# A decoder layer on one core: the first products in another order, two copies on ScalarE, and upper rows loaded from two queues

**Profiler page.** How to read it: one execution, slowest core, us unless ns; L and a number is a source line. 1 busy time by engine, 2 the same in 40 slices (tenths; PEclk the granted TensorE clock), 3 DMA queues, 4 the chain that set the end, 5 groups by cost and what they waited for, 6 DMA issues and landing times. The chain is left out here.

```text
span 580.9 us, 12795 instructions
## 1 busy us (share of the span) xinstructions
PE 541.5 (93%) x3908; PEld 470.3 (81%) x3908; DVE 363.9 (63%) x1194; ACT 315.5 (54%) x861; POOL 166.4 (29%) x269
## 2 busy tenths in 40 slices
PE   5999999999999999999998999999589999999970
PEld 3989899898998989999897566656359999999970
DVE  3365655656556475665667766787477566665775
ACT  4564454545546455454555878777343455555633
POOL 3411312113121231300346658540623111111222
PEclk9999999999999999999999999999799999999995
DMA  8630300303003030082000000020212454552434
GB/s 264 222 125 19 122 23 21 109 18 127 18 18 109 18 127 0 19 330 106 1 2 1 1 2 3 3 75 2 84 47 74 181 182 154 205 186 55 172 110 145
DMA packets 19973, 50.49 MB, mean 87 GB/s; under 512 B 3072, under 2 KB 9472, under 8 KB 17504
## 3 DMA queue, kind: packets, MB, share of 16 engines
q1 hardware_dynamic: 16112, 31.53, 16.1%
q10 hardware_dynamic: 1872, 12.85, 5.9%
q0 software_dynamic: 1952, 5.65, 2.7%
HBM read 35.85 MB, written 14.11 MB: 86 GB/s over the span
## 5 line engine op out<-in xcount | busy, mean ns | idle before, releaser
L1354 ACT ACTIVATE hT<-bank,b 128x128 f32<-128x128 f32 x152 | 53.5, 368 | 61.1 <-PE bank L970 57.3
L970 PE MATMUL bank<-xgT,w 128*128 128x128 f32 x608 | 71.7, 276 | 1.2 <-DVE xgT L1671 0.8
L970 PEld LDWEIGHTS bank<-xgT,w 128*128 128x128 f32 x608 | 69.6, 192 | 1.6 <-issue 1.1
L1105 ACT ACTIVATE Pr<-Sm,nmax 128x128 f32<-128x128 f32 x64 | 25.8, 402 | 70.6 <-DVE nmax L1417 70.5
L632 PE MATMUL bank<-xT_hi,wqk_hi 128*128 128x512 f32 x128 | 56.7, 443 | 6.8 <-DVE wqk_lo L1408 6.3
L1417 DVE CUSTOM_DVE_ANT_0 Sm<-bank,mask 128x128 f32<-128x128 f32 (+1 forms) x128 | 40.7, 356 | 30.2 <-PE bank L676 30.2
L1556 DVE TENSOR_REDUCE xnmax<-bank 128x2 f32<-128x512 f32 x64 | 43.5, 687 | 16.1 <-PE bank L834 15.4
L633 PE MATMUL bank<-xT_lo,wqk_hi 128*128 128x512 f32 x128 | 51.2, 400 | 0.0
L634 PE MATMUL bank<-xT_hi,wqk_lo 128*128 128x512 f32 x128 | 50.9, 398 | 0.0
L566 POOL DMA_INDIRECT y_rows<-ys,row_i x19 | 19.2, 1013 | 102.0 <-DVE ys L1702 102.0
L1215 ACT ACTIVATE xPT<-bank 128x512 f32<-128x512 f32 x64 | 37.7, 595 | 16.3 <-PE bank L855 14.9
(11 more groups left out here) (251 smaller groups left out, 1484.5 us busy)
## 6 DMA issues: line engine op xcount, KB each, us to landing
w<-in_w ACTq DMA_DIRECT2D x12, 1024.0 KB, 6.4
x_slots<-w SPq DMA_DIRECT2D x16, 516.0 KB, 5.0
w_raw<-in_w_attn SPq DMA_DIRECT2D x31, 256.0 KB, 3.5
w<-in_w SPq DMA_DIRECT2D x4, 1024.0 KB, 7.9
xg<-x_slots SPq DMA_DIRECT2D x18, 129.0 KB
acc<-in_x SPq DMA_DIRECT2D x1, 1024.0 KB, 9.3
ctxT<-in_ctxT SPq DMA_DIRECT2D x1, 1024.0 KB, 7.4
w_x<-in_w_x SPq DMA_DIRECT2D x1, 1024.0 KB, 8.1
```

The source lines that it names most:

```text
L970: last = mm(ps_h[f % 4][:, 0:P], w1[e % 2][:, c, f * P:(f + 1) * P], xgT[:, c, :], start=c == 0, stop=c == DC - 1)
L1354: A(hT[:, f, :], ps_h[f % 4][:, 0:P], ACT.Gelu_apprx_tanh, bias=b1[:, e, f:f + 1])\
```

**Starting point.**

| what | before |
|---|---|
| time, median of 3 runs | 586.09 us (585.25 to 586.59) |
| profiled execution, its own time | 582.91 us |
| profiled execution, span | 580.9 us |
| PE busy | 541.5 us (93%) |
| DVE busy | 363.9 us (63%) |
| ACT busy | 315.5 us (54%) |
| POOL busy | 166.4 us (29%) |

**Task.**

```python
k = jnp.einsum('ihd,bpd->biph', W_K, x)        # q and v likewise
attn = jax.nn.softmax(masked / jnp.sqrt(d_head), axis=-1)
z = jnp.einsum('biqp,biph->biqh', attn, v)
out = jnp.einsum('df,bqf->bqd', W_O, z_flat)
...
weights, selected = jax.lax.top_k(gate_probs, K)
h = jax.nn.gelu(jnp.einsum('nd,edf->enf', x, w1) + b1[:, None, :])
expert_out = jnp.einsum('enf,efd->end', h, w2) + b2[:, None, :]
out = jnp.einsum('ne,end->nd', comb, expert_out)
...
x = _layernorm(x + _L0_attn_ref(x, ...), axis=-1)
x = _layernorm(x + _L0_xattn_ref(x, ctx_2048, ...), axis=-1)
x = _layernorm(x + _L0_ffn_ref(x, ...), axis=-1)
```

**Change tried.** A new function `first_units` computes units 0 and 1 of the first head in turn, and each wait of TensorE stands ahead of the product that needs it. VectorE's first cast signals a semaphore of its own. ScalarE copies the transposed rows of the two static tiles into `xgT`, with a tiny Exp ahead of the first. The eight loads of upper rows are shared: the even ones are issued by SyncE, the odd ones by ScalarE.

```diff
@@ SyncE
-            for t in range(TT):
+            for t in range(0, TT, 2):
                 sp.dma_start(y_hi[:, t, :], y_pairs[:, t, 1, :]).then_inc(s[f"yhi_in{t}"], 16)
@@ TensorE
+            def first_units():
+
+                pe.wait_ge(s["x_hi_dve"], 1)
+                pe.wait_ge(s["w_hi_act"], 1)
+                for c in range(DC):
+                    if c == 1:
+                        pe.wait_ge(s["x_hi_act"], 1)
+                    for u in range(2):
+                        a = u * 256 + c * P
+                        out, hi, lo = ps_qk[u][:, :], wqk_hi[0][:, a:a + P], wqk_lo[0][:, a:a + P]
+                        mm(out, hi, xT_hi[:, c, 0:512], start=c == 0, stop=False)
+                        if u == 0:
+                            pe.wait_ge(s["x_split"], c + 1)
+                        mm(out, hi, xT_lo[:, c, 0:512], start=False, stop=False)
+                        if c == 0 and u == 0:
+                            pe.wait_ge(s["wqk_split"], 1)
+                        last = mm(out, lo, xT_hi[:, c, 0:512], start=False, stop=c == DC - 1)
+                        if c == DC - 1:
+                            last.then_inc(s["qk_done"], 1)
...
-            for u in range(4):
+            first_units()
+            for u in range(2, 4):
                 qk_unit(0, 0, u, fill=True)
@@ ScalarE
+            def xgt_evac(count_done):
+
+                act.wait_ge(s["xgt_done"], count_done)
+                A(xgT[:, :, :], bank[4][:, 0:D].rearrange("p (c n) -> p c n", c=DC), ACT.Copy)\
+                    .then_inc(s["xgt_ready"], 1)
+
+            A(warm_e[:, :], eps_rms[:, :], ACT.Exp)
+            xgt_evac(2)
             gate_exp()
...
             for e in range(EARLY):
+                if e >= 1:
+                    xgt_evac(e + 2)
                 gelus(e, e)
...
+            act.wait_ge(s["y_stored"], lo * 16)
+            act.nop(nofuse=True)
+            for t in range(1, TT, 2):
+                act.dma_start(y_hi[:, t, :], y_pairs[:, t, 1, :]).then_inc(s[f"yhi_in{t}"], 16)
@@ VectorE
-            chained(v.tensor_copy(xT_hi[:, 0, 0:512], xT_raw[:, 0, 0:512]))
+            v.tensor_copy(xT_hi[:, 0, 0:512], xT_raw[:, 0, 0:512]).then_inc(s["x_hi_dve"], 1)
+            dve.wait_ge(s["x_hi_dve"], 1)
             low_x(0, 0)
...
-            xgt_evac(2, take=False)
             slots(2)
...
                     rows_of(e, xg_s[:, e, D:W])
-                    xgt_evac(e + 3, take=False)
                     y_add(e, e)
```

More of the change, by code:

```diff
@@ L66, in build_decoder_layer @@
         warm = sb(ctx, "warm", [P, 1])
+        warm_e = sb(ctx, "warm_e", [P, 1])
         nt_a = sb(ctx, "nt_a", [P, TT])
@@ L214, in build_decoder_layer @@
         names = """x_in00 x_in01 x_in1 acc_in wqk_in0 wqk_in1 wv_in wo_in misc_in
-            x0_written slots_zeroed x_hi_act w_hi_act
+            x0_written slots_zeroed x_hi_dve x_hi_act w_hi_act
             zeroed ident_ready mask_ready x_split wqk_hi_ready wqk_split wv_hi_ready wv_split wo_hi_ready wo_split
@@ L1665, in rows_of, with xgt_evac @@
                                        op0=ALU.is_lt, op1=ALU.add).then_inc(s["rows_ready"], 1)
-            def xgt_evac(count_done, take=True):
+            def xgt_evac(count_done):
                 dve.wait_ge(s["xgt_done"], count_done)
-                if take:
-                    v.tensor_copy(token[:, :], xg[:, D:W]).then_inc(s["token_ready"], 1)
+                v.tensor_copy(token[:, :], xg[:, D:W]).then_inc(s["token_ready"], 1)
                 v.tensor_copy(xgT[:, :, :], bank[4][:, 0:D].rearrange("p (c n) -> p c n", c=DC))\
```

**Effect.** Run time stayed within half a per cent, down by 0.28%.

The changed kernel took 583.80 us (median of 21 runs), the kernel before 585.71 us (21 runs, timed in turn with it). The ratio is 0.9972, with a 95% interval of 0.9963 to 0.9981: 0.28% faster. One run of each (903.06 and 1860.37 us) was far slower than the rest and is left out of the ratio. The profiled execution of the changed kernel took 584.04 us with a span of 582.0 us, more than the 580.9 us of the one before.

The account below looks back on a forecast made before the run. TensorE was taken as the bound from the third sum through the attention stages (93% busy). The sum was 586.09 - 1.2 (start) - 0.1 (end), about 584.8 us, in a range of 583.9 to 586.0 us.

Parts of the forecast that it names:

- The start: First products of TensorE: start about 1.0 us earlier; third sum near 11.15 us, after ScalarE empties the first bank.
- The gain of 1.2 us: Start of the kernel: third sum near 11.15 us instead of 12.37 us, expected to reach the end.
- The strongest way to slower: Pause before third sum keeps TensorE slow for twelve products, costing 2.4 us, giving 587.3 us; slower by over 0.2%: 0.07.
- The middle: Start of expert layers: no gain from moving VectorE's copy (431.76 to 432.18 us), as the ranking product holds TensorE.
- The end: Last stage's loads: VectorE's 0.20 us wait for GpSimd's tile shrinks as the second queue brings it earlier; 0.1 to 0.2 us.
- That nothing else moves: Whole kernel: the forecast sum subtracts only 1.2 us at the start and 0.1 us at the end.

**Why the prediction came out in time but not in its parts.**

The part of the change that gains time is TensorE's earlier start, but most of the measured 0.28% did not come again. With the new order of the first products alone the kernel took 582.56 us against 584.13 us on one chip, ratio 0.9978 (0.9968 to 0.9988), and 583.33 us against 583.46 us on another, ratio 1.0005 (0.9983 to 1.0026). Both intervals hold a gain of 0.7 to 1.0 us, and the traces of the start, below, show 0.8 us. With all of the change but the new order the kernel took 584.96 us against 583.46 us, ratio 1.0017 (1.0003 to 1.0032). So the later parts cost, and the start pays for them.

The size of the outcome comes mostly from the kernel before. The whole change hardly moved over three timings (583.80, 583.58, 583.50 us), while the kernel before stood at 585.71 us in the first timing and at 583.74 and 584.13 us beside the two others. There the whole change measured 1.000 (0.9988 to 1.0013) and 0.9995 (0.9984 to 1.0007), clear of the first timing's interval. Of the 1.91 us of the first timing 0.16 and 0.63 us came again.

The prediction was 584.8 us in a range of 583.9 to 586.0 us against 586.09 us before, 0.22% faster. Against the kernel before of the same timing, 585.71 us, 583.80 us were measured, 0.28% faster. The size came out in part by luck; not every step did.

- **The start, that TensorE begins about 1.0 us earlier and that the third sum is then held near 11.15 us by ScalarE's copy: right.** The first product moved from 6.28 to 5.44 us, and the third sum began at 11.44 us, after that copy; in six traces with the new order it began between 10.90 and 11.54 us, although TensorE's clock rose anywhere between 8.6 and 11.4 us in them.
- **The gain of 1.2 us, taken as 12.37 us less 11.15 us: mis-sized, because the old time was one draw of a spread.** Three traces with the old order began the third sum at 12.37, 11.03 and 12.80 us, 12.07 us on average, against 11.24 us for the six of the new order; the first value product began at 14.95 us against 14.13 us on average. That is 0.8 us, from three draws that lie 2.2 us apart. What spreads the old order is mostly TensorE's clock: it makes its first sums at the lower level (512 columns in 0.43 us, 1.2 GHz), and the change to the higher one lay at 12.2, 9.8 and 13.8 us in these three traces, 3.4 to 7.6 us after the first product. The rest is when the second half of the first sum could begin, at 8.48, 8.08 and 8.79 us. With six products of constants, whose result is not used, put in front from 3.4 us on, the clock rose at 7.9 us, and the old order too measured 0.9979 (0.9961 to 0.9997).
  The Trainium skill ("TensorE: Matmul & The Clock Gate", section "Part 1: The HAM clock gate") says that the slower level is the state at rest, that activity lifts it, and that the point differs from run to run; the traces agree, with the 4 us between 9.8 and 13.8 us.
- **The strongest way to slower, that the pause ahead of the third sum would keep the slow pace and cost 2.4 us: it did not come.** (Added to the forecast it gives 587.2 us; the 587.3 us leave out the gain at the end.) The pause was 0.22 us in the first trace and up to 1.23 us in others, and from the second product behind it at the latest TensorE ran at the fast pace (0.40 us each instead of 0.63 us).
- **The middle, where nothing was to be gained because TensorE is held by the ranking product: the sum is right, the reading is not.** In the kernel before, the first expert product waited for VectorE's copy: it began 0.10 us after the copy's end in all six traces with that copy, and 0.38 us after the start of the ranking product. With the copy on ScalarE, ready 1.15 us ahead of the ranking product, it began 0.24 us after it in all five traces. But the 0.14 us are gone again one tile later: the second tile's products began 7.02 us after the first's instead of 6.87 us.
- **The end, 0.1 to 0.2 us gained because VectorE no longer waits 0.20 us for GpSimd: wrong.** That wait is gone, but VectorE's first tile is now issued together with its neighbour and comes 2.63 us after the issue on average (six traces with split loads) instead of 2.25 us (five without). The last of the eight lands earlier (5.2 to 5.5 us after the first issue instead of 5.7 to 6.3 us), but VectorE comes to it only later. From the issue to the start of ScalarE's last instruction it is 11.20 us instead of 11.09 us on average: nothing gained, and the 0.1 us lost are less than the traces of either group differ among themselves.
  The Trainium skill ("DMA: Bandwidth & Descriptors", section "Issuing engines are not separate DMA queues") says that transfers of both engines interleave on the same transfer engines and that only issue time is saved; the trace agrees, since the eight issues took 1.8 us instead of 3.65 us and the first landing still came later.
- **That nothing else moves (the sum has no further term): wrong, and this is the step that failed most.** The new order alone was 582.56 us, with the split loads 582.93 us, and the whole 583.50 us on the same chip, so 0.9 us of 1.6 us were given back; how they divide between the two parts is not shown, as those steps lie inside the noise. Up to 0.44 us may lie in the attention stages, whose instructions the change does not touch: from the first value product to the last score product the five traces with the tile of one column, which the change adds for a tiny Exp, needed 397.09 us on average, the six without it 396.65 us. But two of those six took 396.85 and 396.93 us, and over the products between 100 and 260 us, where most of the difference lies, they took 160.48 and 160.39 us against 160.42 to 160.56 us of the five and 160.04 to 160.08 us of the other four. The tile is declared ahead of nearly all others and moves their places in SBUF; that this costs time is argued and not shown, as a kernel with the tile declared last was not run. Another place is the stop of TensorE near 412 us: from the last score product ahead of it to the first expert product the five took 20.2 to 21.3 us and the six 19.6 to 21.0 us, which overlap.

What stays open is why the kernel before took 585.71 us in the first timing and 583.46, 583.74 and 584.13 us on three chips later. A start that spreads by over 2 us, as the old order's does, is a candidate for part of it; which starts the executions of the first timing had is not known.

**What to carry to other kernels.**

A gap at the very start is worth closing, but size it from several traces: how fast TensorE makes its first products differs between executions of one program, and cheap products in front of the first real one may bring what a reordering brings. Time the parts of a bundled change one by one on the same chip; here one part gained 1.6 us and the two others took 0.9 us back. Then time the whole change again, on more than one chip, beside the kernel before: a ratio of 0.9972 with an interval of 0.1% on either side became 1.000 and 0.9995. Splitting a row of loads over two queues delays the first of them, so it can pay only where a later one is waited for.

**What the runs showed that was not expected.**

One added SBUF tile of four bytes in each partition went with steps of 0.324 instead of 0.313 us at six fixed places among TensorE's products, in every trace that had it, and with shorter steps at others. TensorE's stop near 412 us was 2.1 to 5.0 us long in the traces of these programs; ahead of it ScalarE stood idle for 4.9 us (before) and 6.3 us (changed) while GpSimd issued its scatters; the view names no engine that released it, only "remote":

```profile
415.24 0.38 ACT L1222 ACTIVATE zt<-bank 128x256 f32<-128x256 f32 x1 [4.90 <-remote]
```

That line is from the timeline of the kernel before; the changed kernel's:

```profile
416.61 0.38 ACT L1244 ACTIVATE zt<-bank 128x256 f32<-128x256 f32 x1 [6.31 <-remote]
```

What held ScalarE was not tried.
